# Batch 1's projection in halves with its shifts between batch 0's products, and thirteen down products as three fp32r products each

## The diff under test

Batch 1's projection and queries are done in two halves of 256 tokens, in banks of their own, with a copy for each half. Batch 1's shifts 4 and 5 go between batch 0's denominators, values and output products, with GpSimd's spreads of maxima 4 and 5 ahead of the bias add; batch 1's value products go from before the logits to after the odd half of step 2. Steps 16 to 28 get their down product as three fp32r products: w2 is split into w2h (a ScalarE copy) and w2l (GpSimd), sg into sgh (a ScalarE copy) and sgl, made by VectorE for even and by GpSimd for odd steps. The clamps of steps 18, 21, 24 and 27 go from VectorE to ScalarE.

```diff
-ON_SCALAR = (0, 2, 3, 4, 6, 7, 10, 11)
+ON_SCALAR = (0, 2, 3, 4, 6, 7, 10, 11, 18, 21, 24, 27)
+THREE = tuple(range(E, STEPS - 3))
+LOW_POOL = THREE[1::2]
+LOW_VECTOR = THREE[0::2]
...
-                       (1, slice(0, N), bank[0], bank[1]))
+                       (1, slice(0, N // 2), bank[0], bank[6]), (1, slice(N // 2, N), bank[1], bank[7]))
...
+            def low_product(n):
+                dve.wait_ge(sgh_made, n - THREE[0] + 1)
+                dve.wait_ge(down_done, n - NS + 1)
+                nc.vector.tensor_tensor(sgl[n % NS][:], sg[n % NS][:], sgh[n % NS][:].bitcast(FP32),
+                                        ALU.subtract).then_inc(low_vector, 1)
...
             def step(n):
                 if n in ON_VECTOR:
                     upper(n)
                 product(n - 1)
                 gated(n)
+                if n - 2 in LOW_VECTOR:
+                    low_product(n - 2)
...
+            def high_product(n):
+                act.wait_ge(sg_made, n + 1)
+                act.wait_ge(down_done, n - NS + 1)
+                nc.scalar.copy(sgh[n % NS][:], sg[n % NS][:]).then_inc(sgh_made, 1)
...
             def step(n):
                 activate(n)
                 if n in ON_SCALAR:
                     upper(n)
+                if n - 1 in THREE:
+                    high_product(n - 1)
...
+                if n in THREE:
+                    pe.wait_ge(w2l_made, e // Q + 1)
+                    pe.wait_ge(sgh_made, n - THREE[0] + 1)
+                    nc.tensor.matmul(ACC[b][:], w2h[:, e], sgh[n % NS][:], start=False, stop=False, skip_group_check=True)
+                    nc.tensor.matmul(ACC[b][:], w2l[:, e], sgh[n % NS][:], start=False, stop=False, skip_group_check=True)
+                    if n in LOW_POOL:
+                        pe.wait_ge(low_pool, LOW_POOL.index(n) + 1)
+                    else:
+                        pe.wait_ge(low_vector, LOW_VECTOR.index(n) + 1)
+                    nc.tensor.matmul(ACC[b][:], w2h[:, e], sgl[n % NS][:], start=False, stop=False,
+                                     skip_group_check=True).then_inc(down_done, 1)
+                    return
...
             scores(0)
             project(2)
+            project(3)
             pe.wait_ge(kbd_made, B)
-            warm_up(3, 6)
+            warm_up(2, 6)
             queries(2)
+            queries(3)
             shift(0)
             scores(1)
...
             for g in SHIFTS[0:G]:
                 denominator(0, g)
+            shift(4)
             for g in SHIFTS[0:G]:
                 values(0, g)
+            shift(5)
             add_x(0)
             add_x(1)
-            shift(4)
-            shift(5)
             combine(0)
+            shift(6)
             combine(1)
-            shift(6)
             shift(7)
...
             transpose_xn(1)
-            for g in range(G):
-                values(1, g)
+            warm_up(1, 4)
             logits_high(0)
...
             odd_half(2)
+            for g in range(G):
+                values(1, g)
             spread_gates(0)
```

More of the change, by code:

```diff
@@ L141, in build @@
         mxd = sb("mxd", [P, G, N], FP32R)
-        pr = sb("pr", [P, B, G, N])
+        with nc.sbuf_tensor("pr", [P, B, G, N], FP32) as pr:
+            pass
+        w2h = sb("w2h", [I, E, D], FP32R)
+        w2l = sb("w2l", [I, E, D], FP32R)
+        sgh = [sb(f"sgh{s}", [I, N], FP32R) for s in range(4)]
+        sgl = [sb(f"sgl{s}", [I, N], FP32R) for s in range(4)]
         den = sb("den", [P, N])
@@ L253, in build @@
         w1h_made = sem("w1h_made"); w1l_made = sem("w1l_made")
+        w2h_made = sem("w2h_made"); w2l_made = sem("w2l_made"); sgh_made = sem("sgh_made")
+        low_vector = sem("low_vector"); low_pool = sem("low_pool")
         hb_psum = sem("hb_psum"); ha_psum = sem("ha_psum")
@@ L366, in power_1 @@
                 nc.gpsimd.tensor_scalar(nmr[:, b], mr[:, b], -1.0, None, ALU.mult).then_inc(nmr_made, 1)
+            def low_product(n):
+                pool.wait_ge(sgh_made, n - THREE[0] + 1)
+                pool.wait_ge(down_done, n - NS + 1)
+                nc.gpsimd.tensor_tensor(sgl[n % NS][:], sg[n % NS][:], sgh[n % NS][:].bitcast(FP32),
+                                        ALU.subtract).then_inc(low_pool, 1)
             def choice_1():
@@ L382, in _ @@
             spread_maximum(2)
+            spread_maximum(4)
+            spread_maximum(5)
             pool.wait_ge(rows_in, 32)
             add_bias(0)
-            for n in range(G, 2 * G):
-                spread_maximum(n)
+            spread_maximum(6)
+            spread_maximum(7)
             pool.wait_ge(pk2_in, 16)
@@ L415, in _ @@
             choice_1()
+            pool.wait_ge(gate_made, B)
+            for q in range(QUADS):
+                pool.wait_ge(w2h_made, q + 1)
+                at = slice(q * Q, (q + 1) * Q)
+                nc.gpsimd.tensor_tensor(w2l[:, at], w2_sb[:, at], w2h[:, at].bitcast(FP32),
+                                        ALU.subtract).then_inc(w2l_made, 1)
+            for n in LOW_POOL[:3]:
+                low_product(n)
             pool.wait_ge(sum0_made, 1)
@@ L419, in _ @@
             nc.gpsimd.tensor_tensor(o_sb[:, 0], sum0[:], baseT[:, 0], ALU.add).then_inc(o0_made, 1)
+            for n in LOW_POOL[3:]:
+                low_product(n)
         @block.vector
@@ L491, in divide @@
                 dve.wait_ge(ov_psum, b + 1)
-                dve.wait_ge(q_psum, 2 + b)
+                dve.wait_ge(q_psum, 2 * (b + 1))
                 nc.vector.tensor_tensor(oT[:, b, cols], OV[b][:, cols], rs[:, cols], ALU.mult).then_inc(oT_made, 1)
@@ L755, in renormalise_1 @@
                 act.wait_ge(nmr12_made, 1)
-                act.wait_ge(xlT_psum, 3)
+                act.wait_ge(xlT_psum, len(QUERY_STEPS))
                 for t in range(lo, hi):
@@ L805, in upper, with high_down @@
                                      ).then_inc(above_made, 1)
+            def high_down(q):
+                if q == 0:
+                    act.wait_ge(ov_psum, B)
+                    act.wait_ge(den_psum, B)
+                act.wait_ge(w2_in[q], 16)
+                at = slice(q * Q, (q + 1) * Q)
+                nc.scalar.copy(w2h[:, at], w2_sb[:, at]).then_inc(w2h_made, 1)
+            def high_product(n):
+                act.wait_ge(sg_made, n + 1)
+                act.wait_ge(down_done, n - NS + 1)
+                nc.scalar.copy(sgh[n % NS][:], sg[n % NS][:]).then_inc(sgh_made, 1)
             def step(n):
@@ L817, in _ @@
             project_out(2)
+            project_out(3)
             query(2)
+            query(3)
             for n in SHIFTS[0:G]:
                 exponential(n)
-            for e in range(4):
+            for e in range(3):
                 high_half(e)
             exponential(4)
-            high_half(4)
-            high_half(5)
+            high_half(3)
             exponential(5)
-            high_half(6)
+            for e in range(4, 7):
+                high_half(e)
             exponential(6)
@@ L831, in _ @@
             keep_x1(1)
-            for e in range(7, 10):
-                high_half(e)
+            high_half(7)
+            high_half(8)
             high_part(0)
-            high_half(10)
+            high_half(9)
             high_part(1)
-            for e in range(11, E):
+            for e in range(10, 14):
                 high_half(e)
@@ L845, in _ @@
             activate(0)
+            high_half(14)
+            high_half(15)
             gates(0)
@@ L856, in _ @@
             step(8)
-            for n in range(9, 13):
-                step(n)
+            step(9)
+            high_down(0)
+            step(10)
+            step(11)
+            step(12)
             bases(0)
@@ L861, in _ @@
             gates(1)
-            for n in range(14, 16):
-                step(n)
+            step(14)
+            high_down(1)
+            step(15)
             base_out(0)
-            for n in range(16, 18):
-                step(n)
+            high_down(2)
+            step(16)
+            high_down(3)
+            step(17)
             act.wait_ge(down_done, E)
@@ L888, in project @@
                 b, cols, xt, _ = QUERY_STEPS[i]
-                if b:
+                if i == 2:
                     pe.wait_ge(xlT_made, 1)
+                elif i == 3:
+                    pe.wait_ge(q_made, 1)
                 for t in range(cols.start // P, cols.stop // P):
@@ L901, in queries @@
                 pe.wait_ge(xlT_made, i + 1)
-                if b:
-                    pe.wait_ge(q_made, 1)
+                if i == 2:
+                    pe.wait_ge(kbd_made, B)
+                elif i == 3:
+                    pe.wait_ge(vbd_made, 1)
                 nc.tensor.matmul(qw[:, cols], par("wqT"), xlT[:, b, cols], start=True, stop=True).then_inc(q_psum, 1)
@@ L907, in scores @@
                 pe.wait_ge(kbd_made, b + 1)
-                pe.wait_ge(q_made, 2 + b)
+                pe.wait_ge(q_made, 2 * (b + 1))
```

(5 more changed lines are left out.)

## The program it belongs to

```python
x = x + attention(layernorm(x), ctx)          # x: 2 x 512 x 128, 16 heads of 8, 32 context rows
xf = layernorm(x)
xn = xf * rsqrt(mean(xf * xf) + EPS) * norm_scale
logits = xn @ wg + bg                         # 16 experts, the best 4 gated by a softmax
h = einsum('th,ehd->etd', xn, w1) + b1        # every expert is computed for every token
a = minimum(h[..., ::2], 7); b = clip(h[..., 1::2], -7, 7)
s = a * sigmoid(1.702 * a) * (b + 1)
y = einsum('eti,eih->eth', s, w2) + b2
out = xf + einsum('eth,te->th', y, gate_full)
```

## Where the time went without the edit

| | us |
|---|---|
| time, median of 3 (lowest to highest) | 114.52 (114.48 to 114.77) |
| the profiled execution, time / span | 114.57 / 112.8 |
| TensorE busy | 105.2 (93%) |
| VectorE busy | 90.3 (80%) |
| ScalarE busy | 55.9 (50%) |
| GpSimd busy | 37.9 (34%) |
| TensorE / VectorE busy from 34 to 66 us (32 us) | 32.0 / 27.7 |
| TensorE / VectorE busy from 66 to 108 us (42 us) | 42.0 / 36.4 |

### Profiler output for the unedited kernel

How to read it: one execution, slowest core, us unless ns; L and a number is a source line. 1 busy time by engine, 2 the same in 40 slices (tenths; PEclk the granted TensorE clock), 3 DMA queues, 4 the chain that set the end, 5 groups by cost and what they waited for, 6 DMA issues and landing times.

```text
span 112.8 us, 1495 instructions
## 1 busy us (share of the span) xinstructions
PE 105.2 (93%) x427; PEld 65.6 (58%) x428; DVE 90.3 (80%) x216; ACT 55.9 (50%) x104; POOL 37.9 (34%) x55
## 2 busy tenths in 40 slices
PE   5999789959979999999999999999999999999990
PEld 2564233616857567677666646666667666666640
DVE  0497967973899999638999998888986888888871
ACT  4123455688769642896399723325822433223300
POOL 1063899499149926990190000003100000000000
PEclk9999999999999999999999999999999999999999
DMA  2859991000000897413200009995355320000002
GB/s 63 290 144 293 335 310 43 3 0 6 0 0 12 227 312 280 166 50 93 93 0 0 3 24 250 227 317 144 104 169 165 106 93 0 0 0 0 0 0 93
DMA packets 8551, 12.44 MB, mean 110 GB/s; under 512 B 1072, under 2 KB 3904, under 8 KB 8544
## 3 DMA queue, kind: packets, MB, share of 16 engines
q1 hardware_dynamic: 8256, 12.05, 34.9%
q10 hardware_dynamic: 288, 0.32, 0.8%
HBM read 11.77 MB, written 0.59 MB: 110 GB/s over the span
## 4 chain that ended last, share of the span: by engine, by line
PE 86%; ACT 5%; DVE 5%; issue 1%; DVEq 0%; ACTq 0%
PE bank L1091 24%; PE bank L1051 13%; PE bank L1052 12%; PE bank L1055 12%; PE bank L884 5%; PE bank L934 3%; ACT pr L742 2%; PE bank L913 2%; PE bank L941 2%; PE bank L1043 2%; PE bank L904 2%; ACT qT L731 1%; PE bank L1031 1%; PE bank L976 1%; PE bank L954 1%
## 5 line engine op out<-in xcount | busy, mean ns | idle before, releaser
L792 ACT ACTIVATE ge<-bank,b_sb 128x512 f32<-128x512 f32 x32 | 21.8, 683 | 30.3 <-PE bank L1055 29.0
L1051 PE MATMUL bank<-xh,w1h 128*128 128x512 f32 x64 | 34.9, 545 | 0.0
L1091 PE MATMUL bank<-sg,w_sb 128*128 128x512 f32 x62 | 31.4, 593 | 0.0
L1052 PE MATMUL bank<-xh,w1l 128*128 128x512 f32 x64 | 25.4, 398 | 0.0
L1055 PE MATMUL bank<-xlo,w1h 128*128 128x512 f32 x64 | 25.3, 395 | 0.0
L624 DVE SCALAR_TENSOR_TENSOR sg<-ge,pg 128x512 f32<-128x512 f32 x31 | 22.0, 710 | 1.2 <-ACT ge L792 1.0
L597 DVE TENSOR_SCALAR bt<-bank,b1p 128x512 f32<-128x512 f32 x24 | 17.9, 748 | 5.5 <-PE bank L1055 5.5
L1051 PEld LDWEIGHTS bank<-xh,w1h 128*128 128x128 f32 x64 | 12.1, 188 | 8.4 <-DVE bt L597 3.4
L1052 PEld LDWEIGHTS bank<-xh,w1l 128*128 128x128 f32 x64 | 12.1, 189 | 6.5 <-issue 5.0
L614 DVE SCALAR_TENSOR_TENSOR pg<-bt,gates 128x512 f32<-128x512 f32 x23 | 15.7, 683 | 0.0
L1091 PEld LDWEIGHTS bank<-sg,w_sb 128*128 128x128 f32 x62 | 11.6, 188 | 4.3 <-issue 1.7
(11 more groups left out here) (111 smaller groups left out, 119.0 us busy)
## 6 DMA issues: line engine op xcount, KB each, us to landing
gates<-gate_rows SPq DMA_DIRECT2D x29, 256.0 KB, 4.0
w_sb<-in_w SPq DMA_DIRECT2D x4, 512.0 KB, 7.6
w_sb<-in_w SPq DMA_DIRECT2D x4, 256.0 KB, 7.9
x_sb<-in_x SPq DMA_DIRECT2D x2, 256.0 KB, 3.9
out<-o_sb SPq DMA_DIRECT2D x1, 256.0 KB, 3.4
out<-o_sb SPq DMA_DIRECT2D x2, 128.0 KB, 1.8
cx<-in_ctx ACTq DMA_DIRECT2D x1, 160.0 KB, 3.8
pk<-in_first ACTq DMA_DIRECT2D x1, 148.5 KB, 4.4
```

The costliest lines, as they stand in the source:

```text
L792: nc.scalar.activation(ge[n % NS][:], HA[n % 2][:], ACT.Gelu_apprx_sigmoid, bias=b1_sb[:, n % E:n % E + 1]).then_inc(ge_made, 1)
L1051: nc.tensor.matmul(dst[:], high, xh[:, b], start=True, stop=False)
L1052: nc.tensor.matmul(dst[:], low, xh[:, b], start=False, stop=False)
L1091: nc.tensor.matmul(ACC[b][:], w2_sb[:, e], sg[n % NS][:], start=False, stop=last, skip_group_check=True).then_inc(down_done, 1)
```

## Expected

The prediction took TensorE to carry the chain of waits in front and tail: 114.5 - 1.2 (front) - 1.4 (tail, 2.2 less 0.8) = 111.9 us, with 110.4 to 113.4 in 8 of 10 cases.

## Timing with the edit

The kernel now needs 7.0% more time.

The changed kernel takes 123.02 us (median of four runs, 121.96 to 124.04) against 114.64 us for the kernel before (114.48 to 114.83): 1.0699 times as long, 95% interval 1.0599 to 1.0800. The profiled execution took 121.96 us, with a span of 120.2 us.

The account below looks back on a forecast made before the run.

Parts of the forecast that it names:

- 1.2 gained in the front: Front: batch 1's queries in halves save 0.6 us, its value products leaving the chain 0.6 us; 1.2 us earlier.
- 2.2 in the tail: Tail, TensorE: thirteen down products as three fp32r products each save 0.17 us; 2.2 us.
- 0.8 given back by waits: Tail: VectorE's waits for four clamps moved to ScalarE delay the third product's subtraction; 1.7 us possible, half taken, 0.8.
- 0.6 forecast: Front: second half's product overlaps the first half's copy, so batch 1's scores may start earlier; an estimate of 0.6 us.
- The price of a product: Tail, TensorE: fp32 down product 0.86 us, fp32r 0.23, three take 0.69; each of thirteen saves 0.17 us.
- The prediction's way to the other side: Tail: VectorE falls behind, thirteen third products wait about 0.4 us each, 5.2 against gains of 3.4; 116.3 us; slower 0.10.

Follow-up runs that it names:

- The front alone: Changed kernel with all down products in fp32, the four clamps back on VectorE, no splits of w2 or gated products; 113.09 us against 114.54, ratio 0.9886.

## Looking back

### Why the prediction was wrong

The forecast was 111.9 us: 1.2 gained in the front, 2.2 in the tail, 0.8 given back by waits. Measured were 123.02 us against 114.64 (122.36 by the median from which the differences here start). What failed is the last term, the 0.8 us.

**The front was right.** Halving batch 1's projection and moving its value products was to bring 1.2 us. In the traces the scores of batch 1 start 0.70 us earlier (13.38 instead of 14.08 us, 0.6 forecast) and the first down product in the loop of steps 1.2 us earlier (39.74 instead of 40.94). The front alone took 113.09 us against 114.54, 1.45 less. One detail differs: with the front alone the logits' last products start 1.7 us earlier (25.91 instead of 27.64), but the gates are spread only 1.4 us earlier (31.10 instead of 32.53), since the value products in their new place end 0.3 us after the gate is ready.

**The price of a product was right.** Three fp32r products at 0.23 us for one fp32 product at 0.86 were to save 0.17 us a step. Where nothing waits, a step of the changed kernel lasts 2.09 us (85.47 to 87.56) against 2.27 (88.45 to 90.72) before. Thirteen of these, 2.2 us, were really gained, and were lost again several times over.

**The step that failed: "four could give back 1.7 us, and I take half, 0.8".** VectorE's gating had waited 0.42 us for ScalarE's two-pass clamp in the kernel before, and the forecast took that idle time as the price. Two things were missed. First, these waits were longer in the tail: the four gatings waited 2.17, 2.41, 0.67 and 1.26 us, 6.5 in all, 1.6 each. ScalarE's program puts the copy of a gated product and the gelu ahead of the two clamp passes, and it waits there itself: 1.52 us for VectorE's gated product ahead of step 18, 0.96 us for TensorE's even half ahead of step 21. Second, and more, the price is set by what stands behind the wait in VectorE's program. Before the change nothing there held TensorE up, which was busy without a break from 34 to 66 us, where these gatings stood; the change put there the subtraction that TensorE's next down product needs, and TensorE's own order lets nothing pass that product.

**The main cause of the measured loss is this pairing:** the subtraction is queued behind a gating that waits for ScalarE's clamp. Its inputs were ready at 76.20 us and it started at 79.71; TensorE stood 3.4 us, and 2.9 us six steps later, 6.3 of the 8.0 us that it lost before third products. Two runs show it, each removing one half of the pairing. With the subtraction moved ahead of the gating, and nothing else changed, the kernel took 117.12 us, and these two holes came to 0.01 and 1.11 us. With the four clamps back on VectorE, which gives it four passes more and takes eight from ScalarE, it took 117.19. Either gives back 5.2 of the 9.3 us by which the changed kernel is slower than its front alone.

**The rivals.** The prediction's way to the other side was a VectorE with too much work, with 0.4 us lost in each of thirteen steps and 116.3 us in the end. It had the right product waiting, for the wrong reason where the large loss is concerned: the same work in another order took 5.2 us less, and four passes more on VectorE took 5.2 us less. For what remains it is not far off: with the better order the third products still wait 4.3 us in all, and the time is 117.12. With all thirteen low parts on VectorE as well, a full step of it lasts 2.46 us against TensorE's 2.09, and that kernel took 117.99 us. The other rival, GpSimd's passes holding VectorE up, is a second cause, and not a small one. Without GpSimd's low parts, and with them six of the thirteen conversions, but otherwise as changed, the kernel took 119.32 us, 3.0 less; the two long holes were 2.30 and 1.26 us instead of 3.37 and 2.93. By this comparison up to 2.7 of the 6.3 us of the two holes go with GpSimd's low parts, more than half of the second hole among them. With the better order, taking those parts out as well brought 117.12 to 115.07 us. The two causes overlap: both edits together give back 7.3 us, less than 5.2 and 3.0.

**What stays open.** That last kernel is still 2 us slower than the front alone, where seven conversions at 0.17 us should have made it 1.2 faster. Its trace shows 2.7 of these 3.2 us: 1.2 before third products, nearly all of it (1.04) at step 18, in which VectorE is behind from a wait for ScalarE; about 0.45 ahead of step 16 (down product of step 16 at 77.50 instead of 77.05 us), where GpSimd's split of w2 makes a gating take 1.77 us; and 1.0 after the down product of step 29, with an idle 0.5 us in which TensorE waits for VectorE. These parts are read from the trace and were not tried one by one; a version that combines the better order with the clamps on VectorE was not run.

### What to carry to other kernels

Idle time that a profile shows before an instruction is the price of a wait only for what stands there now. When a change puts new work behind a wait, ask when the new work is due and what stands behind its consumer: here a wait of 2.2 us on an engine that had been off the chain became a hole on the one that sets the end, of 2.3 us by itself and of 3.4 us with GpSimd's pass beside the subtraction. A value that another engine needs soon belongs ahead of anything in the same queue that waits for a third engine, and swapping one product for three cheaper ones costs a copy and a subtraction on engines whose step may then be the longer one.

### What the runs showed of the hardware

VectorE's passes with two tensors in SBUF and GpSimd's passes hold each other up. In the changed kernel a subtraction of 0.68 us took 1.75 when it began at 79.71 inside a GpSimd pass of 1.33 us that ended at 80.91, just 0.55 before its own end: of its 0.68 us only 0.13 went by in the 1.20 us beside GpSimd, so it all but stood still. A gating took 1.80 and a gated product 1.12 beside GpSimd's passes. It can go the other way: two VectorE passes that began at 103.22 and 103.83 us took 0.68 each, and the GpSimd pass beside them, from 103.43, took 2.23 us; GpSimd's six subtractions took 1.33 to 2.23. VectorE's clamp, which reads its tensor from PSUM, took 735 to 750 ns in all 20 instances, also at 92.27 us inside a GpSimd pass. The Trainium skill, page "SBUF — State Buffer", section "Who interferes with whom", states the rule: "A DVE instruction with two SBUF inputs contends with a GpSimd instruction that reads SBUF". The trace agrees.

A hole in TensorE's work can cost more than its length. After the 3.37 us hole the granted clock was 0.50 for 3.1 us, which cost another 1.5 us; with only the even steps converted a hole of 2.30 us was followed by a mean of 0.57 over 4.0 us; after the 2.93 us hole of the changed kernel the clock stayed at 1.00. The Trainium skill, page "TensorE: Matmul & The Clock Gate", section "What's actually happening", gives the two states as 2.4 and 1.2 GHz with activity deciding between them; the rows agree with the two levels. The four runs of the changed kernel had mean granted clocks of 0.981, 0.982, 0.972 and 0.972 at 121.96, 122.36, 123.68 and 124.04 us, so the slower two may have had a second such stretch; only the first was traced.
